# A mixture-of-experts layer: weight preparation spread over more steps, combination weights moved to the end

### Which function is being tuned?

```
h    = rmsnorm(einsum('bct,bcd->bdt', x, cond_w[cond]), rms_weight)
p    = top2(softmax(h @ router_w))            # 8 experts, the two weights sum to 1
moe  = sum over the two experts e:  p_e * (silu(h @ w_gate[e]) * (h @ w_up[e])) @ w_down[e]   # F = 256
sh   = (silu(h @ sw_gate) * (h @ sw_up)) @ sw_down
out  = x + moe + sh
```

### What does the change do?

With R0 = 8 and LEAST = 4, the step at which expert n is first used is `need(n)`. The prefix `prep_at(n)` was `need(n) - 3`.

- Weight preparation: the two sums go from `need - 5` to `need - 9` and `need - 8`, the fold from `need - 4` to `need - 6` and its spread one step behind it, the high parts start at `need - 4`, and the low part of down is written at `need - 1` where it was `need + 1`. The load of the expert three places on is issued at `need + 1` (was `need + 2`), behind the transpose of rows in SyncE's program.
- TensorE reads the expert's number of the next step before the down projection of this one.
- The tables of the routing: marks are made for step and token alone (39 columns for each of 32 products, where it was 4 x 39), part of it on GpSimd; the inversion is at step 4 (was 6).
- `h` has a place of its own for every tile (ten of them in the space of later weights), so that normalising waits for no store and no transpose, and the stores come after all transposes.
- The routing weights are not in the rows' scales any more. They are applied in the combination: on even tiles ScalarE scales the second row, GpSimd adds, VectorE scales and adds; on odd tiles VectorE does two scale-and-add operations.

```
+        def need(n):
+            return R0 + LEAST * (n - 1)
+        def sums_at(n, m):
+            return (3, 5)[n - 1] + m * (n - 1) if n < 3 else need(n) - 9 + m
+        def fold_at(n):
+            return (4, 7)[n - 1] if n < 3 else need(n) - 6
+        def high_at(n, c):
+            return (5 if n == 1 else need(n) - 4) + (c + 1) // 2
+        def down_low_at(n):
+            return high_at(n, DC - 1) + 1
...
             for t in range(N):
...
-                for n in range(1, NE - ST):
-                    if t == prep_at(n) + 5:
-                        load_expert(n + ST)
                 if R0 <= t + 3 < N:
                     turn_rows(t + 3)
+                for n in range(ST + 1, NE):
+                    if t == down_low_at(n - ST) + 2:
+                        load_expert(n)
...
             def invert():
...
-                    ins = t_.matmul(pMarks, one_hot_row[:, m, :], marks[:, m].rearrange("p w t -> p (w t)"), start=(m == 0), stop=(m == NM - 1))
+                    ins = t_.matmul(pMarks, one_hot_row[:, m, :], marks[:, 1, m, :], start=(m == 0), stop=(m == NM - 1))
...
             def combine(i):
...
-                v.tensor_tensor(sums[:, i, :], sums[:, i, :], y_mine[:, i, 0, :], ALU.add).then_inc(summed, 2)
+                if on_pool(i):
+                    dve.wait_ge(paired, i // 2 + 1)
+                else:
+                    dve.wait_ge(y_loaded[i], 16)
+                    link(v.scalar_tensor_tensor(sums[:, i, :], y_mine[:, i, 1, :], share[:, 1, i:i + 1], sums[:, i, :],
+                                                ALU.mult, ALU.add))
+                v.scalar_tensor_tensor(sums[:, i, :], y_mine[:, i, 0, :], share[:, 0, i:i + 1], sums[:, i, :],
+                                       ALU.mult, ALU.add).then_inc(summed, 1)
...
+            def scale_second(i):
+                act.wait_ge(y_loaded[i], 16)
+                act.wait_ge(p2_ready, 1)
+                sc.activation(y_mine[:, i, 1, :], y_mine[:, i, 1, :], ACT.Copy, scale=p2[:, i:i + 1]).then_inc(second_scaled, 1)
...
+            e = [0] * (N + 1)
             for t in range(N + 2):
                 if t < N:
-                    gate_up(t)
+                    gate_up(t, e[t])
...
-                    if t == prep_at(n) - 1:
+                    if t == fold_at(n):
                         fold(n)
-                if t == 6:
+                    if t == fold_at(n) + 1:
+                        spread(n)
+                if t == 4:
                     invert()
+                if t + 1 < N:
+                    e[t + 1] = step_expert(t + 1)
                 if t >= 2:
-                    down(t - 2)
-                for n in range(1, NE):
-                    if t == prep_at(n) - 1:
-                        spread(n)
+                    down(t - 2, e[t - 2])
                 if 1 <= t <= N:
                     transpose_a(t - 1)
```

More of the change, by code:

```diff
@@ L46, in adaln_moe_kernel @@
     RING = 4
-    HR = 6
+    HE = 10
+    HL = NT - HE
     LEAST = TOP * NT // E
@@ L84, in adaln_moe_kernel @@
         junk = ring[:, 1]
-        marks = ring[:, :, :, :].rearrange("p l s d -> p (l s d)")[:, 0:NM * 4 * NR].rearrange("p (m w t) -> p m w t", w=4, t=NR)
+        marks = ring[:, :, :, :].rearrange("p l s d -> p (l s d)")[:, 0:2 * NM * NR].rearrange("p (w m t) -> p w m t", w=2, t=NR)
         a = sb("a", [P, 2, F])
@@ L213, in adaln_moe_kernel @@
         h_ready = sem("h_ready")
-        h_stored = [sem(f"h_stored{s}") for s in range(HR // 2)]
-        h_turned = [sem(f"h_turned{s}") for s in range(HR)]
+        early_stored = sem("early_stored")
+        h_stored = sem("h_stored")
+        h_turned = [sem(f"h_turned{i}") for i in range(NT)]
         small_reduced = sem("small_reduced")
@@ L237, in adaln_moe_kernel @@
         rank_ready = sem("rank_ready")
+        row_ready = sem("row_ready")
+        steps_marked = sem("steps_marked")
         order_ready = sem("order_ready")
@@ L388, in _ @@
             load_x(0, 0, 4)
-            sp.wait_ge(cw_loaded[0], 32)
             load_x(1, 4, 8)
+            sp.wait_ge(cw_loaded[1], 32)
             load_shared()
             load_x(2, 8, NT)
-            for b in range(NP):
-                for i in (2 * b, 2 * b + 1):
-                    turn_h(i)
+            for i in range(NT):
+                turn_h(i)
+            for b in range(HE // 2, NP):
+                store_h(b)
+            for b in range(HE // 2):
                 store_h(b)
@@ L402, in _ @@
                     load_expert(2)
-                    sp.wait_ge(gu_lo_ready, 1)
                     load_expert(3)
-                for n in range(1, NE - ST):
-                    if t == prep_at(n) + 5:
-                        load_expert(n + ST)
-                for g in range(4):
-                    if t == prep_at(E) + 5 + 2 * g:
-                        load_sums(g)
                 if R0 <= t + 3 < N:
                     turn_rows(t + 3)
+                for n in range(ST + 1, NE):
+                    if t == down_low_at(n - ST) + 2:
+                        load_expert(n)
+                for g in range(4):
+                    if t == down_low_at(E) + 2 + 2 * g:
+                        load_sums(g)
                 if 0 <= t - 3 < R0:
@@ L508, in scatter, with mark_tokens @@
                                       bounds_check=TOP * NT * P - 1, oob_is_err=False).then_inc(scattered[t % RING], 16)
+            def mark_tokens():
+                pool.wait_ge(steps_marked, 1)
+                pool.wait_ge(const_ready, 10)
+                g_.tensor_tensor(marks[:, 1], marks[:, 0], along(token[:, :, :].rearrange("p k i -> p (k i)"), NR), ALU.mult
+                                 ).then_inc(marks_ready, 1)
             def pair_up(i):
-                pool.wait_ge(y_loaded[i], 16)
+                pool.wait_ge(second_scaled, i // 2 + 1)
                 g_.tensor_tensor(y_mine[:, i, 0, :], y_mine[:, i, 0, :], y_mine[:, i, 1, :], ALU.add).then_inc(paired, 1)
+            mark_tokens()
             for t in range(R1 + 3):
@@ L521, in _ @@
                     pool.wait_ge(rows_table, 1)
-                    for b in range(NP - HR // 2, NP):
-                        pool.wait_ge(h_stored[b % (HR // 2)], 16 * (b // (HR // 2) + 1))
+                    pool.wait_ge(early_stored, 16 * (HE // 2))
                 if routed_step(t + 4):
@@ L729, in place_slots @@
                 link(v.tensor_scalar(step_i[:, :], slot_f[:, :], 0.5 - P / 2, 1.0 / P, ALU.add, ALU.mult))
-                link(v.tensor_copy(step_f[:, 0:TOP * NT], step_i[:, :]))
-                link(v.scalar_tensor_tensor(row_f[:, 0:TOP * NT], step_f[:, 0:TOP * NT], float(-P), slot_f[:, :], ALU.mult, ALU.add))
+                link(v.tensor_copy(step_f[:, :], step_i[:, :]))
+                v.scalar_tensor_tensor(row_f[:, :], step_f[:, :], float(-P), slot_f[:, :], ALU.mult, ALU.add).then_inc(row_ready, 1)
             def step_tables():
-                for b in range(NP - HR // 2, NP):
-                    dve.wait_ge(h_stored[b % (HR // 2)], 16 * (b // (HR // 2) + 1))
+                dve.wait_ge(h_stored, 16 * (HL // 2))
                 by_step = along(iota_tile[:, :], E)
@@ L744, in mark_steps @@
             def mark_steps():
-                link(v.tensor_tensor(marks[:, :, 0, :], across(iota_step[:, :], NM), along(step_f[:, :], NR), ALU.is_equal))
-            def mark_tokens():
-                v.tensor_tensor(marks[:, :, 1, :], marks[:, :, 0, :], along(token[:, :, :].rearrange("p k i -> p (k i)"), NR), ALU.mult)
+                v.tensor_tensor(marks[:, 0], across(iota_step[:, :], NM), along(step_f[:, :], NR), ALU.is_equal).then_inc(steps_marked, 1)
             def mark_rows(part):
+                if part == 0:
+                    dve.wait_ge(row_ready, 1)
+                    dve.wait_ge(h_stored, 16 * (HL // 2))
                 some = slice(part * NT // 2, (part + 1) * NT // 2)
@@ L756, in mark_rows, with shares @@
                                 ).then_inc(row_hots_ready, 1)
-            def weights():
+            def shares():
                 dve.wait_ge(p2_ready, 1)
[L761 to L773, removed]
+                link(v.tensor_scalar(share[:, 0], p2[:, :], 1.0, None, ALU.add))
+                link(v.reciprocal(share[:, 0], share[:, 0]))
+                link(v.tensor_tensor(share[:, 1], share[:, 0], p2[:, :], ALU.mult))
@@ L775, in slot_tables @@
             def slot_tables():
                 dve.wait_ge(inverse_ready, 1)
[L778 to L781, removed]
+                link(v.tensor_copy(slot_mark[:, :], pMarks))
@@ L782, in slot_tables @@
+                v.tensor_scalar(second[:, :], slot_mark[:, :], 0.0, float(NT * P), ALU.is_lt, ALU.mult)
+                v.tensor_scalar(missing[:, :], slot_mark[:, :], 0.0, float(NONE), ALU.is_equal, ALU.mult)
+                link(v.scalar_tensor_tensor(taken_off[:, :], slot_mark[:, :], 0.0, slot_mark[:, :], ALU.is_gt, ALU.subtract))
```

(50 more changed lines are left out.)

85 lines of the change are left out of this document (36 added, 49 removed).

### What does the profiler show before the change?

The page is one execution under the profiler, slowest core; times in us unless marked ns, Lnnn a source line. Parts: engine busy times, 40 slices in busy tenths (PEclk is TensorE's granted clock), DMA queues, the critical chain, the costliest instruction groups (busy, mean ns, idle before and its releaser), DMA issues.

```text
span 381.7 us, 5662 instructions
## 1 busy us (share of the span) xinstructions
PE 290.1 (76%) x1418; PEld 139.7 (37%) x1418; DVE 225.3 (59%) x655; ACT 170.8 (45%) x346; POOL 141.4 (37%) x152
## 2 busy tenths in 40 slices
PE   0667629677727878969787896878889979999950
PEld 0223324233412434434343342434444434544410
DVE  3246367986671584757576474755735414448866
ACT  1287442453340573756566374564634414433210
POOL 4576200010064353433344242442444422224980
PEclk9899657898985899999999998999999989999965
DMA  3899990850039389694939669364568998439997
GB/s 120 322 327 250 246 280 2 345 204 3 0 88 251 83 237 238 197 228 167 253 104 274 159 194 234 97 151 122 136 157 201 239 252 259 103 65 296 397 374 275
DMA packets 91821, 75.65 MB, mean 198 GB/s; under 512 B 70666, under 2 KB 70666, under 8 KB 91792
## 3 DMA queue, kind: packets, MB, share of 16 engines
q1 hardware_dynamic: 80688, 49.59, 50.0%
q0 software_dynamic: 6752, 17.31, 15.5%
q10 hardware_dynamic: 4352, 8.39, 5.9%
HBM read 41.72 MB, written 20.71 MB: 164 GB/s over the span
## 4 chain that ended last, share of the span: by engine, by line
PE 49%; DMA 16%; DVE 16%; issue 10%; POOL 4%; ACT 2%; SPq 1%; POOLq 0%; DVEq 0%; ACTq 0%
PE pG L1066 32%; PE pY L1095 10%; DMA W<-y_rows 4%; DMA ring<-ring 4%; DMA ring<-h_rows,from_rows 3%; DMA cw<-in_L_cond_weights_dram,cond_idx 3%; PE pT L1078 3%; DMA W<-h 2%; POOL cw L449 2%; DVE stage L830 2%; DVE a L794 2%; DVE amax L797 2%; PE pY L1033 2%; ACT silu L934 1%; DVE h L755 1%
## 5 line engine op out<-in xcount | busy, mean ns | idle before, releaser
L1066 PE MATMUL pG<-W,ring 128*128 (+1 forms) x564 | 140.3, 402 | 28.8 <-issue 26.3
L1095 PE MATMUL pY<-W,aT 128*128 (+1 forms) x330 | 84.4, 394 | 10.5 <-DVE aT L812 7.4
L1066 PEld LDWEIGHTS pG<-W,ring 128*128 128x128 f16 x564 | 57.5, 102 | 94.4 <-issue 45.6
L506 POOL DMA_INDIRECT y_rows<-y,to_rows x39 | 41.8, 1073 | 118.8 <-ACT y L959 118.8
L794 DVE SCALAR_TENSOR_TENSOR a<-pG,h,silu 128x256 f32<-128x256 f32 x39 | 18.9, 484 | 70.2 <-ACT silu L934 70.2
L934 ACT ACTIVATE silu<-pG,h 128x256 f32<-128x256 f32 x39 | 18.5, 473 | 81.2 <-PE pG L1066 75.8
L499 POOL DMA_INDIRECT ring<-h_rows,from_rows x39 | 40.6, 1042 | 37.0 <-DVE from_rows L783 26.2
L1095 PEld LDWEIGHTS pY<-W,aT 128*128 128x128 f16 x330 | 32.6, 100 | 53.4 <-issue 15.3
L959 ACT ACTIVATE y<-pY,y_scale 128x512 f32<-128x512 f32 x47 | 32.2, 686 | 37.3 <-PE pY L1095 35.0
L812 DVE TENSOR_TENSOR aT<-pT,aT 128x256 f16<-128x256 f32 x55 | 23.3, 423 | 34.5 <-ACT aT L948 34.4
L941 ACT ACTIVATE a_scaled<-a,r 128x256 f32<-128x256 f32 x55 | 27.5, 500 | 15.4 <-DVE r L801 15.0
(11 more groups left out here) (170 smaller groups left out, 288.3 us busy)
## 6 DMA issues: line engine op xcount, KB each, us to landing
W<-y_rows ACTq DMA_DIRECT2D x16, 512.0 KB, 7.5
h_rows<-h SPq DMA_DIRECT2D x8, 512.0 KB, 3.8
stage<-in_L_ffn_w_gate_dram SPq DMA_DIRECT2D x8, 512.0 KB, 3.7
stage<-in_L_ffn_w_up_dram SPq DMA_DIRECT2D x8, 512.0 KB, 4.6
stage<-in_L_ffn_w_down_dram SPq DMA_DIRECT2D x8, 512.0 KB, 6.5
out_dram<-stage SPq DMA_DIRECT2D x16, 256.0 KB, 2.6
W<-in_x_dram SPq DMA_DIRECT2D x2, 1024.0 KB, 5.3
W<-in_x_dram SPq DMA_DIRECT2D x1, 2048.0 KB, 13.2
```

The lines of the kernel that those rows point to most:

```text
L506: g_.indirect_dma_start(out=y_rows, out_offset=IndirectOffsetOnAxis(ap=to_rows[:, t - R0:t - R0 + 1], axis=0), in_=y[:, t % RING, :], in_o ...
L1066: ins = t_.matmul(pG[t % 2][:, :].rearrange("p (m f) -> p m f", m=2), rows_of(t)[:, u * DC + c, :], gu_chunk(W[:, e, w, 0:GU], c), start=( ...
L1095: ins = t_.matmul(pY[t % 2][:, :], aT[:, t % 2, u, c * P:(c + 1) * P], W[:, e, w, GU + c * D:GU + (c + 1) * D], start=(c == 0 and m == 0), ...
```

### How fast was the old version?

| | |
|---|---|
| measured, three runs | 389.56, 381.61, 389.12 us |
| profiled execution: its own time / its span | 383.41 / 381.7 us |
| TensorE matmul busy | 290.1 us (76%) |
| VectorE busy | 225.3 us (59%) |
| ScalarE busy | 170.8 us (45%) |
| GpSimd busy | 141.4 us (37%) |
| chain that ended last | PE 49%, DMA 16%, DVE 16%, issue 10% |
| mean granted TensorE clock | 0.902 |

### Did it help?

Run time went down by 6.6%.

The changed kernel takes 357.42 us (median of four runs, 356.05 to 357.93), the kernel before, with one more run of it, 385.37 us (381.37 to 389.56). The ratio is 0.934, with a 95% interval of 0.928 to 0.940. The profiled execution took 357.28 us, its span is 355.5 us where before had 381.7 us.

The account below looks back on a forecast made before the run. VectorE's and the DMA engines' work, about 15 and 16 us per cycle, was taken to keep a cycle above 16.5 us, at 18.3 us. The terms 389 - 33 - 13 - 1 + 3 gave 345 us; predicted 344 us, between 329 and 362.

Parts of the forecast that it names:

- What bounds the routed steps: Routed steps: TensorE waits around an expert's preparation, 5.2 us a cycle; VectorE and DMA work keeps a cycle above 16.5 us.
- the preparation's waits on TensorE: Routed steps: waits at the last low part, the spread and the scale chain before the next silu, 5.2 us a cycle.
- Its size: Routed steps: 39 steps go from 212 us to 179 us at 4.6 us a step, a gain of 33 us.
- its cycle of one expert: Routed steps: four steps from 186.10 to 207.78, 21.7 us, forecast to take 18.3 us.
- the way to the other side: Expert reloads: ScalarE stands 9 us for each of five, 45 us, end costs 5 us; 392 us, slower at chance 0.02.
- The shared steps: Before the first routed step: inversion two steps sooner, then bound by eight shared steps and expert 1's weights; 13 us off.
- The ring of h: The freed ring of h was to give 1 us more.
- The end: Combination at the end: odd tiles take two operations, some eight more, 5 us, perhaps 2 hidden; 3 us lost.
- The sum: Whole kernel: 389 - 33 - 13 - 1 + 3 = 345 us.

### Why was the prediction right in direction and range, and too high in the gain?

Forecast were 344 us (its own sum gives 345 us), between 329 and 362 us, and faster with a chance of 0.95. Measured were 357.42 us. The range held it; the gain was put at 45 us and is 28 us.

**The main cause of the gain.** The routed steps take 183.2 us instead of 209.5 us, counted from the silu of step 8 to that of step 47. These 26.4 us are as much as the whole span gained (26.2 us); what was won ahead of them (6.9 us) was lost at the end (7.1 us). In this stretch TensorE stood, for each new expert, ahead of the gate matmul that needs its weights and at the spread of its scale; with the same matmuls it is now idle 14.0 us instead of 29.6 us, and busy 169.2 us instead of 179.9 us, of which the lower clock accounts for about 5 us. Two parts of the change do most of this, and either does most of it by itself. On the kernel before, the new steps of the preparation alone bring the stretch to 185.7 us and the whole to 364.1 us; reading the expert's number ahead of the waits alone brings it to 191.8 us and the whole to 364.8 us. With both taken back in the changed kernel the stretch takes 202.6 us and the kernel 368.0 us; with the reading alone taken back 188.2 and 361.8 us, with the steps alone 182.7 and 347.2 us. So the two together are worth 19.4 us of the 26.4 us in the changed kernel, and the other parts of the change 6.9 us. Which of those other parts it is was not tested.

**What bounds the routed steps: half right.** The prediction named the preparation's waits on TensorE and priced them at 5.2 us a cycle of four steps, and said that their new places would win 33 us. The waits were there, and the new places removed them. But the reading of the number was not priced at all, and with it in place the new places win nothing: with the number read early and the preparation at its old places the stretch takes 182.7 us. There TensorE still stands for the preparation (8.9 us in seven waits at the gate, 6.3 us in seven at the spread), while the new places put other waits in their stead (11.0 us in eight waits ahead of the down projection). In the kernel before, the gate matmul started 0.86 us behind the last low part of its weights; with the early reading it is 0.21 us. The prediction also left out the clock, which gave about 5 us of the 26.4: before, five gate passes of the stretch took 4.2 to 4.5 us for 2.8 us, one of them with a granted clock of 0.60, so mostly at 1.2 GHz, behind a wait of TensorE of 1.98 us; these cost about 8 us more than at full clock, and the three slow passes of the changed kernel about 3 us. The Trainium skill, page "TensorE: Matmul & The Clock Gate", section "Part 1: The HAM clock gate", says that a hardware monitor halves the array's clock by how busy the array has lately been. The trace agrees: with the number read early and the old preparation steps the waits are shorter, and the granted clock of the stretch is 1.00, where it was 0.96. A wait of the same length did not always bring the lower clock, though, as the last section shows. The prediction's argument that a cycle cannot come down to 16.5 us, since VectorE has 15 us and the DMA engines 16 us of work in it, doesn't follow from these figures, which are both below 16.5.

**Its size: 26.4 us for 33.** 4.6 us a step were forecast and 4.70 came. (Counted from gate pass to gate pass, as the forecast counted its 212 us, the stretch went to 184.8 us for 179, a gain of 27.4 us.) The prediction laid its cycle of one expert over all 39 steps. But the last eleven prepare no expert, and they had little to win: 48.7 us for 51.0. The seven cycles with a preparation take 19.2 us on average, where they took 22.6 us and 18.3 us were forecast, and they were not alike: 23.0 us for steps 8 to 12, then 16.9 to 19.9 us. For what is missing there the trace points to the way to the other side that the prediction named, at 45 us: ScalarE stood 11.4 us in five waits for reloads. Four of them were passed on to TensorE ahead of the down projection, 7.5 us in all, and two of the passes behind such a wait ran slow (2.74 and 2.52 us for 1.46). At steps 41, 43 and 45 the transposed rows were late by about 1 us each. With the sums one step later the waits for reloads vanished, and yet the stretch grew to 195.4 us and the kernel to 368.5 us, since the sums and the maximum then fell behind the weight parts of the expert before in the same step, and TensorE stood at the fold that reads them for 10.7 us in six waits. What issuing the loads earlier would win was not measured.

**The shared steps: 4.8 us for 13.** The prediction took 13 us off, since the inversion comes two steps sooner and the first routed step is then bound by the eight shared steps and by expert 1's weights. What it named did come: with experts 1 and 2 alone put back to their old steps (and the sums of expert 3 one step later, since they would fall on those of expert 2), this stretch takes 46.9 us for 60.2 us, 13.3 us less. But the prediction read only what was removed from the stretch, not what was put into it, and that term stood at nothing. The first two experts have places of their own in the change: the sums of expert 2 moved from step 7 to steps 5 and 6, its fold from step 8 to step 7, its first high part from step 9 to step 8, on top of expert 1. TensorE stood 2.70 us ahead of a down projection, where ScalarE had waited for the scales of expert 1, and 1.50 us at the fold of expert 2 in step 7, and passed the delay on: down projection, ScalarE, VectorE's last low part, gate matmul at 110.8 us, which ran slow (4.45 us for 2.76). With experts 1 and 2 at their old steps the silu of step 8 starts at 105.9 us instead of 115.2 us, and the kernel takes 347.5 us. That is the largest sum lost, about 10 us of the time.

**The ring of h: 2.1 us for 1.** Right in kind, small in size. Kernels with the changed start reach the silu of step 0 at 58.8 to 59.9 us, kernels with the old one at 61.9 to 63.1 us. That it is the ring and nothing else of the start was not tested.

**The end: 7.1 us lost for 3.** Counted were eight more operations of 0.6 us with 2 us hidden. Measured, VectorE has 7.1 us more to do in the combination (21.5 us in 24 operations for 14.4 us in 16), and none of it is hidden: in the last 16 us VectorE is busy 12.8 us and TensorE and ScalarE not at all. The price of 0.6 us was read from the last eight additions of the kernel before, which ran behind GpSimd's work. A scale-and-add takes 0.75 us there (0.70 us from start to start) for 0.68 us of a plain addition, and while GpSimd adds as well, both kinds take 1.3 us on average and up to 1.75 us. The combination also starts three steps later, so that 23 operations lie behind the last silu, where it was 13. With the combination of the kernel before (one addition a tile, weights left out, start three steps sooner) the end is 21.0 us again and the kernel takes 351.8 us. The Trainium skill, page "VectorE: DVE Perf Modes", section "The TRN2 errata", says that operations on on-chip memory pay a fixed extra per instruction on this chip, so that splitting work into more instructions costs beyond its elements. The trace agrees in kind: operations on 128x1 take 0.14 to 0.17 us, those on 128x512 up to 0.75 us when GpSimd doesn't add, and 512 times the elements cost only about five times as much. How much of the 7.1 us is the count of operations, and how much the later start, no run takes apart.

**The sum.** 33, 13, 1 and -3 us were forecast; 26.4, 4.8, 2.1 and -7.1 us came. The base was 389 us in the forecast and 385.4 us with one more run.

### What carries over to other kernels?

When two changes both hide the same wait, measure each alone before either gets the credit; in the changed kernel the new steps alone are worth 14.4 us, the early reading alone 19.9 us, and both together 19.4 us. On an engine that takes its program in order, put what needs no waiting (reading a number for the next step) ahead of the waits, and don't queue what TensorE reads next behind work of the same step that may itself have to wait. If work is moved earlier in a periodic schedule, read the first periods on their own: there it lands on work that was not moved, and fixing two of eight experts was worth about 10 us.

### What did the runs show of the hardware that was not expected?

- Where TensorE reads a number from on-chip memory behind its waits, the next matmul starts 0.85 to 0.89 us behind what released it (seven gate passes of the kernel before), and 0.20 us when the number had been read before (eight gate passes with the old preparation steps). It is the same ahead of the down projection: 0.81 us before, 0.14 us in the changed kernel. Over 39 steps at the old preparation steps this was worth 17.7 us (kernel before) and 19.9 us (changed kernel).
- While GpSimd adds two 128x512 float32 tiles, VectorE's operation on such tiles takes 1.3 us on average and up to 1.75 us, and 0.68 us (addition) or 0.75 us (scale-and-add) when GpSimd does not. In the changed kernel the 1.75 us stand up to the end of GpSimd's last addition at 341.09 us, and the 0.75 us behind it.
- With the number read early and the preparation at its old steps the changed kernel locks in: five cycles in a row, from the silu of step 15 to that of step 35, repeat within 0.01 us at 5.55, 5.83, 4.11 and 4.11 us. At the same places the kernel before took between 21.7 and 23.5 us a cycle.
- Waits of 1.98 us ahead of the same gate pass ended in both ways in the kernel before: the pass at 164.39 us took 2.76 us, that at 207.78 us 4.46 us at a granted clock of 0.60. The first in the timeline:

```profile
164.39 2.76 PE L1066 MATMUL pG<-W,ring 128*128 x12 [1.98 <-issue]
```
